# A division split between GpSimd and VectorE, and keys awaited by head

## The diff under test

GpSimd multiplies the numerator by R. VectorE forms dR as before, and then (dR - 2) times the product that GpSimd left, which is minus the quotient; the minus sign goes into the gate that multiplies y when it is added to x. The separate VectorE operation that made (dR - 2)R is gone. The feed-forward block no longer waits for the keys' loads; TensorE waits for them in the attention block, for the first four heads at once and for the twelve others in four sets of three, whose loads are issued set by set.

```diff
@@ GpSimd, state mixing, slot s
                 if unit(s - 2):
                     m = s - 2
+                    pool.wait_ge(inverted, m + 1)
+                    nc.gpsimd.tensor_tensor(ND[:, m % NR, 0], ND[:, m % NR, 0], R[:, m % 2], ALU.mult).then_inc(rest, 1)
                     pool.wait_ge(kp0, m + 1)
@@ VectorE, state mixing
+            nc.vector.tensor_scalar(minus_gate[:], g.gate[:, 0:1], -1.0, None, ALU.mult).then_inc(gate_turned, 1)
+            dve.wait_ge(gate_turned, 1)
             ln_vector(dve)
...
-                        ins = nc.vector.scalar_tensor_tensor(out=xt, in0=pY[:, k, :], scalar=g.gate[:, 0:1], in1=xt,
+                        ins = nc.vector.scalar_tensor_tensor(out=xt, in0=pY[:, k, :], scalar=minus_gate[:], in1=xt,
                                                              op0=ALU.mult, op1=ALU.add)
...
-                if unit(v):
-                    dve.wait_ge(product, v + 1)
-                    nc.vector.scalar_tensor_tensor(out=ND[:, v % NR, 1], in0=ND[:, v % NR, 1], scalar=2.0, in1=R[:, v % 2],
-                                                   op0=ALU.subtract, op1=ALU.mult).then_inc(rest, 1)
...
                 if unit(v):
+                    dve.wait_ge(product, v + 1)
                     dve.wait_ge(rest, v + 1)
                     if v >= 2:
                         dve.wait_ge(y_turned, v - 1)
-                    nc.vector.scalar_tensor_tensor(out=Y[:, v % 2], in0=ND[:, v % NR, 1], scalar=-1.0, in1=ND[:, v % NR, 0],
-                                                   op0=ALU.mult, op1=ALU.mult).then_inc(y_ready, 1)
+                    nc.vector.scalar_tensor_tensor(out=Y[:, v % 2], in0=ND[:, v % NR, 1], scalar=2.0, in1=ND[:, v % NR, 0],
+                                                   op0=ALU.subtract, op1=ALU.mult).then_inc(y_ready, 1)
@@ sync engine, end of the feed-forward block
                     for h in range(HEADS // 4):
-                        sp.dma_start(g.KT[:, h, :], kt_scratch[:, h, :]).then_inc(kt_in, 16)
+                        sp.dma_start(g.KT[:, h, :], kt_scratch[:, h, :]).then_inc(g.first_keys_in, 16)
                 if n == NT + OUTPUT:
                     sp.wait_ge(o_summed, NT)
-                    for h in range(HEADS // 4, HEADS):
-                        sp.dma_start(g.KT[:, h, :], kt_scratch[:, h, :]).then_inc(kt_in, 16)
+                    for k in range(4):
+                        for h in range(HEADS // 4 + k, HEADS, 4):
+                            sp.dma_start(g.KT[:, h, :], kt_scratch[:, h, :]).then_inc(g.keys_in[k], 16)
...
-            sp.wait_ge(kt_in, HEADS * 16)
@@ TensorE, scores of the attention block
+                if half == 0 and u == 0:
+                    pe.wait_ge(g.first_keys_in, HEADS // 4 * 16)
+                if half == 0 and u < HEADS and u % 4 == 1:
+                    pe.wait_ge(g.keys_in[u // 4], 48)
```

More of the change, by code:

```diff
@@ L247, in mixer_keys_and_values @@
         sums = t.sb("sums", [P, 2, 4])
-        small = t.sb("small", [P, 2, 2])
+        small, minus_gate = t.sb("small", [P, 2, 2]), t.sb("minus_gate", [P, 1])
         wkv = t.sb("wkv", [P, DC, 2 * D])
@@ L265, in mixer_keys_and_values @@
         v_out = [t.sem(f"v_out{k}") for k in range(VR)]
-        ones_made, blanks, ident_made = (t.sem(s) for s in ("ones_made", "blanks", "ident_made"))
+        ones_made, blanks, ident_made, gate_turned = (t.sem(s) for s in ("ones_made", "blanks", "ident_made", "gate_turned"))
         prep, prep_act, coef_ready, decays_blank, decays_ready = (
@@ L727, in bit_ffn_and_queries @@
         v_in, q_out = [t.sem(f"v_in{k}") for k in range(VR)], [t.sem(f"q_out{k}") for k in range(GRP)]
-        kt_in, wq_in, bq_in, bp_in, bp_blank, x_out = (t.sem(k) for k in ("kt_in", "wq_in", "bq_in", "bp_in", "bp_blank", "x_out"))
+        g.first_keys_in, g.keys_in = t.sem("first_keys_in"), [t.sem(f"keys_in{k}") for k in range(4)]
+        wq_in, bq_in, bp_in, bp_blank, x_out = (t.sem(k) for k in ("wq_in", "bq_in", "bp_in", "bp_blank", "x_out"))
         xn, xmax, xstep, xinv, xshift, xq = (t.sem(k) for k in ("xn", "xmax", "xstep", "xinv", "xshift", "xq"))
```

## What the kernel has to compute

```
# k = layernorm(x), v = ctx_2048, w = -exp(time_decay), u = time_first
y_t = (a + exp(u + k_t) * v_t) / (b + exp(u + k_t))       # numerator / denominator
a   = exp(w) * a + exp(k_t) * v_t
b   = exp(w) * b + exp(k_t)
x   = x + tanh(g_xattn[0]) * y
x   = x + tanh(g_ffn[0])   * bitlinear_ffn(layernorm(x))
# second block: keys and values are ctx_2048 @ Wkv + bkv, quantized; 16 heads of 32
x   = x + tanh(g_xattn[1]) * attention(layernorm(x), ctx_2048)
x   = x + tanh(g_ffn[1])   * gated_ffn(layernorm(x))
```

## Baseline

| what | value |
|---|---|
| median of three runs | 1502.17 us |
| profiled execution's own time | 1501.82 us |
| its span | 1500.0 us |
| VectorE busy | 1233.3 us (82%) |
| TensorE busy | 1167.3 us (78%) |
| ScalarE busy | 988.8 us (66%) |
| GpSimd busy | 830.2 us (55%) |

### Its profile

The page is one execution under the profiler, slowest core; times in us unless marked ns, Lnnn a source line. Parts: engine busy times, 40 slices in busy tenths (PEclk is TensorE's granted clock), DMA queues, the critical chain, the costliest instruction groups (busy, mean ns, idle before and its releaser), DMA issues.

```text
span 1500.0 us, 24334 instructions
## 1 busy us (share of the span) xinstructions
PE 1167.3 (78%) x8240; PEld 566.4 (38%) x8240; DVE 1233.3 (82%) x2128; ACT 988.8 (66%) x1161; POOL 830.2 (55%) x824
## 2 busy tenths in 40 slices
PE   3878874699995288777878878888878888878896
PEld 1344442355552023233334334444434444433442
DVE  5899997678874399999999999899999899997120
ACT  3959975889993276766666776666776666776130
POOL 5444542011120267777777787777777777777320
PEclk9989996799998556677669999999999999999898
DMA  7745726515547255555555555675565665565322
GB/s 280 264 142 154 230 81 230 178 48 147 148 151 284 92 178 176 177 172 170 170 174 184 181 183 171 191 222 186 188 196 167 197 219 188 188 193 176 101 92 92
DMA packets 282398, 261.01 MB, mean 174 GB/s; under 512 B 59041, under 2 KB 225953, under 8 KB 279458
## 3 DMA queue, kind: packets, MB, share of 16 engines
q1 hardware_dynamic: 270306, 255.13, 53.1%
q10 hardware_dynamic: 11968, 4.33, 1.1%
HBM read 162.80 MB, written 96.60 MB: 173 GB/s over the span
## 4 chain that ended last, share of the span: by engine, by line
POOL 39%; issue 17%; PE 6%; DVE 3%; ACT 0%; DMA 0%; POOLq 0%; SPq 0%; DVEq 0%; ACTq 0%
POOL at_ET L1633 29%; POOL at_nbias L1624 4%; PE at_pG L1497 3%; PE at_pG L1480 2%; POOL at_HT L1674 2%; DVE at_SS L1537 2%; POOL at_ON L1642 1%; DVE at_EW L1546 1%; POOL at_OT L1682 1%; POOL at_rstd L1662 0%; POOL X L1651 0%; DMA at_wp<-in_Wp 0%; POOL at_wp L1618 0%; DVE X L1583 0%; ACT at_E L1724 0%
## 5 line engine op out<-in xcount | busy, mean ns | idle before, releaser
L1724 ACT ACTIVATE at_E<-at_SS,at_nbias 128x2048 uint8<-128x2048 f32 x256 | 512.6, 2002 | 265.5 <-POOL at_nbias L1624 265.2
L1537 DVE TENSOR_SCALAR_CACHE_REDUCE at_SS<-at_pS,NQS 128x1024 f32<-128x1024 f32 x512 | 634.5, 1267 | 47.7 <-PE at_pS L1408 46.2
L1633 POOL CAST at_ET<-at_EP 128x2048 f16<-128x2048 uint8 x256 | 484.0, 1891 | 13.2
L1408 PE MATMUL at_pS<-KT,at_QT 128*128 128x512 bf16 x1024 | 366.2, 445 | 124.1 <-DVE at_SS L1537 94.5
L1421 PEld LDWEIGHTS at_pO<-VI,at_ET 128*128 128x128 f16 x4096 | 170.1, 100 | 266.5 <-POOL at_ET L1633 155.5
L1421 PE MATMUL at_pO<-VI,at_ET 128*128 128x32 f16 x4096 | 184.4, 181 | 75.0 <-POOL at_ET L1633 54.4
L1480 PE MATMUL at_pG<-X 128*128 128x512 f16 x704 | 201.7, 388 | 1.9 <-DVE X L1574 1.9
L1546 DVE STREAM_TRANSPOSE at_EW<-at_E 128x512 uint32<-128x512 uint32 x256 | 180.9, 706 | 9.4 <-ACT at_E L1724 9.4
L1624 POOL TENSOR_SCALAR at_nbias<-at_low 128x1 f32<-128x1 f32 x256 | 74.1, 289 | 206.9 <-DVE at_SS L1537 197.2
L1408 PEld LDWEIGHTS at_pS<-KT,at_QT 128*128 128x128 bf16 x1024 | 71.8, 101 | 211.0 <-DVE at_SS L1537 133.5
L1497 PE MATMUL at_pG<-X,at_HT 128*128 128x512 f16 x352 | 96.2, 407 | 12.8 <-DVE X L1583 8.4
(11 more groups left out here) (210 smaller groups left out, 1648.7 us busy)
## 6 DMA issues: line engine op xcount, KB each, us to landing
e_scratch<-at_EW SPq DMA_DIRECT2D x256, 256.0 KB, 2.1
at_EP<-e_scratch SPq DMA_DIRECT2D x256, 256.0 KB, 3.0
fq_raw<-in_w SPq DMA_DIRECT2D x24, 704.0 KB, 5.4
VI<-in_w SPq DMA_DIRECT2D x16, 1024.0 KB, 6.2
X<-up_scratch SPq DMA_DIRECT2D x44, 256.0 KB, 3.1
X<-down_scratch SPq DMA_DIRECT2D x88, 128.0 KB, 2.8
kt_scratch<-mx_KTS SPq DMA_DIRECT2D x16, 512.0 KB, 4.5
KT<-kt_scratch SPq DMA_DIRECT2D x16, 512.0 KB, 8.3
```

The source lines that it names most:

```text
L1408: ins = nc.tensor.matmul(pS[:, half, 512 * w:512 * w + 512], QT[:, i, :], g.KT[:, head_of(u), lo:lo + 512], start=True, stop=True)
L1537: nc.vector.tensor_scalar(SS[:, u % RING, half * HALF:(half + 1) * HALF], pS[:, half, :], g.NQS[:, q, h:h + 1], None, ALU.mult, ALU.min, a ...
L1633: nc.gpsimd.tensor_copy(ET[:, r].rearrange("p g k (a j) -> p g k a j", a=4), EP[:, r].bitcast(U8).rearrange("p (a g j k) -> p g k a j", a= ...
L1724: nc.scalar.activation(E[:, u % 2, :], SS[:, u % RING, :], ACT.Exp, bias=nbias[:, h:h + 1], scale=-1.0, accum_out=total[:, q % 2, h:h + 1] ...
```

## A guess before measuring

VectorE's own list was taken to bound state mixing: 0.68 us saved against 0.3 to 0.9 us of new collision per unit, over sixteen units likeliest minus 2.5 us, giving 1499.7 us; range 1493 to 1506 us.

## On the chip

Run time stayed within half a per cent, up by 0.35%.

The changed kernel takes 1504.49 us (median of 20 runs, 1501.71 to 1508.50) against 1500.01 us for the kernel before in 20 runs (1495.59 to 1504.61). The ratio is 1.0035 with a 95% interval of 1.0026 to 1.0044, about 5 us more. The range of the prediction held the time; the direction was wrong.

A forecast was written before the change was run, and what follows sets the result against it.

The forecast's parts named there:

- The range of the prediction: Whole kernel: the time was to lie between 1493 and 1506 us, likeliest 1499.7 us.
- the direction: Whole kernel: likeliest 1499.7 us; chances 0.31 for faster, 0.61 for within 0.3%, 0.08 for slower.
- VectorE bounds state mixing, so its own list counts.: State mixing, 140 to 220 us: VectorE is hardly ever idle, so its own list's time counts, sixteen times.
- The removed operation gives 0.68 us a unit, 11 us in all.: State mixing: dropping VectorE's subtraction that ended the reciprocal saves 0.68 us a unit, 11 us over sixteen units.
- The added collision costs 0.3 to 0.9 us a unit, likeliest about 0.5.: State mixing: GpSimd's added multiplication of about 1.5 us per unit costs VectorE 0.3 to 0.9 us a unit.
- minus 2.5 us: State mixing: likeliest net change over sixteen units, saving and added collision together, within minus 6 to plus 3 us.
- One collision costs up to 0.96 us.: State mixing: a VectorE operation taking 0.68 us alone takes 1.64 us when it runs into a GpSimd operation.
- It might be the place that is bad.: State mixing, follow-up forecast: multiplication at the front of GpSimd's slot gives scans about 960 ns, 1494 to 1498 us.
- The way to the slower side: State mixing: both GpSimd operations hit VectorE's two-input work, each unit loses about 0.5 us net, 1510 us; slower 0.08.
- Awaiting the keys by head gives nothing.: Before attention: no gain, as the block still waits for nine stores of queries issued until 494.6 us; keys land earlier.
- The sum itself: State mixing: minus 0.4 to plus 0.2 us a unit, for sixteen units minus 6 to plus 3 us.

## Review

### Why the prediction was wrong

The main cause: in state mixing VectorE sets the pace, and GpSimd's added multiplication of 128x512 f32 holds VectorE up for longer (14.2 us over sixteen units) than the removed VectorE operation had taken (9.6 us by the distance between starts). With that multiplication cut to 4 columns and everything else kept, the kernel took 1489.08 us (0.9925 of before) instead of 1504.49 us (1.0035).

- *VectorE bounds state mixing, so its own list counts.* Right. Its idle time there did not grow for GpSimd or ScalarE (6.0 and 7.9 us after, 6.0 and 8.1 us before) and by only 0.7 us for TensorE, and the stage followed its durations.
- *The removed operation gives 0.68 us a unit, 11 us in all.* Nearly right. In back-to-back work the starts are 0.60 us apart, as neighbouring durations overlap by about 0.08 us; that is 9.6 us. The kernel with the cut multiplication ended the stage 9.2 us earlier than before.
- *The added collision costs 0.3 to 0.9 us a unit, likeliest about 0.5.* This is the step that failed; its size was 0.89 us, the upper end (the stage is 14.2 us shorter for sixteen units when the multiplication is cut to 4 columns; by the timed medians it is 15.4 us, 0.96 us a unit). It turned minus 2.5 us into plus 5 us in the stage: 16 x (0.89 - 0.60) = 4.6 us by this sum, 5.1 us in the trace. I had counted on a good part of the GpSimd time falling on operations that cost nothing. That the subtraction of the keys' remainders behind the new operation would slide onto VectorE's second pair of scans was foreseen, but not given a price of its own. In six of sixteen slots the second pair then took 2.61 or 2.76 us instead of 1.25 to 1.73 us. The scans rose from a mean of 962 to 1136 ns, 11.1 us, and three groups of other two-input operations by 1.9 to 2.7 us each, while two fell by 0.6 and 1.1 us.
- *One collision costs up to 0.96 us.* Slightly low as a bound: it was read from one operation that took 1.64 instead of 0.68 us. In the kernel before, another that takes 0.68 us alone took 1.76 us (1.08 us more), and in the kernel after the rounding took 1.53 instead of 0.41 us (1.12 us more). Short operations are held as long: one on 16 columns took 1.06 instead of 0.14 us.
- *It might be the place that is bad.* It isn't, for the one other place tried: moved to the front of GpSimd's slot, where that engine was idle, the multiplication gave 1504.16 us; the scans went back to 937 ns and the key operations and the last division step took over (1114 to 1217 ns). Nor is the cost tied to the removed operation: added to the kernel before, with its result unused, nearly the same multiplication made it 1512.51 us (1.0080).
- *The way to the slower side: both GpSimd operations hit two-input work, and each unit loses about 0.5 us net, 1510 us.* This is the mechanism that the traces show, at 0.3 us a unit net (5.1 us over sixteen units).
- *Awaiting the keys by head gives nothing.* Wrong by 2 to 3 us for the keys' part alone. The block's end was indeed set by the stores of the queries, and attention still starts 25.7 us after the start of VectorE's last operation. But the keys' part alone gives 1498.10 us (0.9982, 0.9967 to 0.9996). In five traces without the sync engine's wait for the keys, attention to the end lasts 995.5 to 996.2 us, in three with it 998.2 to 999.0 us. About 1 us of it is seen at the load of Wp, which lands in 4.9 to 5.2 instead of 6.1 to 6.2 us; why it does was not shown, nor where the rest comes from. The order of the loads is not it: in the old order, with the wait at TensorE, the time is 1497.12 us (0.9978). On top of the change to state mixing the timed runs show no gain: with that change alone 1504.51 us (1.0029), with the keys' part too 1504.49 us (1.0035).
- *The range, 1493 to 1506 us.* It held the time in part by luck. It was counted from 1502.17 us, the median of the three runs known then; twenty runs give 1500.01 us. The sum itself allowed at most plus 3 us, and 4.5 us more were measured.

What bears on the collisions is told by the Trainium skill in "GPSIMD Engine Reference", section "Key points": GpSimd shares its SBUF interfaces with VectorE, with contention where VectorE's instruction has two SBUF inputs or is in a 2-port mode. This case's traces agree: scans and two-input products are stretched, the reduction (662 ns before and after) and the update of x, which reads one operand from PSUM (738 ns), are not; the rounding, with one SBUF input, takes 0.41 us alone and 1.53 us beside GpSimd, which fits the page only if it is in such a mode, and no run here shows whether it is. The Trainium skill in "Trainium Architecture — The Big Picture", section "What this means for kernel authors", calls it an exclusive lock and not a split of bandwidth; a 16-column operation that takes 1.06 us, ending 0.04 us after the GpSimd operation beside it, fits that.

### What to carry to other kernels

Where VectorE is never idle and its list is mostly two-input work in SBUF, moving an operation to an idle GpSimd isn't free: price the GpSimd operation at what it cost here, 0.6 to 0.9 us of VectorE's time per 128x512 f32 product, not at zero and not at an average over lucky places, and compare it with the 0.60 us that such a product costs VectorE itself. The test is cheap: cut the moved operation to a few columns and keep its waits; what the time falls by is the collision's share, as long as VectorE is not idle before the operation that takes the product, since the cut one also hands over sooner. When two changes come together, look at the spans of the stages apart, and at more than one trace of each kernel, since one stage's gain may cover a part of another's loss.

### What was not expected of the hardware

- Moving a GpSimd operation within the slot moved the delay to other instructions and left the sum alone: the scans 1136 to 937 ns, the stage's end 247.00 and 247.44 us.
- A VectorE operation on 16 columns can cost 1.06 us instead of 0.14 us, because a GpSimd operation stood in its way.
- With the wait for the keys moved from the sync engine at the end of one block to TensorE in the next, that block's first large load landed about 1 us sooner after its issue (4.9 to 5.2 against 6.1 to 6.2 us, in eight traces), with attention as a whole 2 to 3 us shorter. By an estimate the wait had been met before the sync engine came to it: the keys' loads are issued by 473.6 us and land 8.3 us later by their median, and the nine stores ahead of the wait are issued until 494.6 us.
